# Three shared blocks behind the expert loop, sixteen gathered places, and six output tiles summed by TensorE

**Profiler page.** One profiled execution on the slowest core, in us unless ns is written; L12 is line 12 of the kernel. 1 busy time (PEld: TensorE's weight loads), 2 busy tenths in 40 slices (PEclk: granted clock), 3 DMA queues, 4 the chain that ended last, 5 costly groups with the idle time before them and its releaser, 6 DMA issues.

```text
span 255.9 us, 5299 instructions
## 1 busy us (share of the span) xinstructions
PE 209.3 (82%) x1279; PEld 183.7 (72%) x1279; DVE 173.9 (68%) x541; ACT 130.9 (51%) x340; POOL 139.9 (55%) x146
## 2 busy tenths in 40 slices
PE   1657999879996988699899989999999999932930
PEld 1645876568885876588788878999899999921720
DVE  0762678884989889833799786867877877623540
ACT  3304757636943441133488666767667665660300
POOL 0587267260975457500378777777776544550480
PEclk9999999999799999999999999999999999995795
DMA  5846213364263234610068696755565322227920
GB/s 144 305 153 196 80 42 118 79 210 150 88 198 106 97 99 164 204 64 0 23 186 258 206 305 220 227 183 145 166 222 191 125 85 72 76 82 287 407 106 20
DMA packets 18988, 38.96 MB, mean 152 GB/s; under 512 B 3504, under 2 KB 11696, under 8 KB 18960
## 3 DMA queue, kind: packets, MB, share of 16 engines
q1 hardware_dynamic: 14400, 26.18, 30.8%
q0 software_dynamic: 4560, 12.46, 15.2%
HBM read 23.16 MB, written 8.26 MB: 123 GB/s over the span
## 4 chain that ended last, share of the span: by engine, by line
PE 55%; DVE 24%; issue 8%; ACT 4%; POOL 3%; DMA 2%; DVEq 1%; ACTq 0%; SPq 0%
PE psG L748 6%; PE psG L750 6%; PE psG L749 6%; PE psX L711 4%; PE psH L759 3%; PE psY L782 3%; PE psX L712 2%; PE psY L786 2%; PE psY L785 2%; PE psY L784 2%; PE psY L783 2%; PE psH L760 2%; PE psG L740 2%; PE psG L884 2%; DVE psG L1096 2%
## 5 line engine op out<-in xcount | busy, mean ns | idle before, releaser
L452 POOL DMA_INDIRECT y_d<-ysb,didx x47 | 47.8, 1017 | 25.0 <-DVE didx L1276 14.5
L447 POOL DMA_INDIRECT rows<-xn_d,gidx x32 | 31.8, 995 | 27.8 <-PE psY L838 18.5
L439 POOL TENSOR_TENSOR W<-stage,W 128x256 fp32r<-128x256 f32 (+1 forms) x24 | 24.7, 1059 | 17.3 <-ACT W L516 17.3
L748 PE MATMUL psG<-W,xT 128*128 x94 | 30.6, 326 | 0.0
L750 PE MATMUL psG<-W,xT 128*128 x94 | 30.4, 323 | 0.0
L749 PE MATMUL psG<-W,xT 128*128 x94 | 30.3, 322 | 0.0
L1058 DVE TENSOR_TENSOR hid<-act,psG 128x176 f32<-128x176 f32 (+1 forms) x58 | 20.2, 348 | 14.8 <-ACT act L538 14.0
L538 ACT ACTIVATE act<-psG 128x176 f32<-128x176 f32 (+1 forms) x58 | 19.0, 328 | 20.9 <-PE psG L750 19.6
L1048 DVE TENSOR_TENSOR xT<-psX,xT 128x256 fp32r<-128x256 f32 x55 | 23.3, 424 | 4.6 <-ACT xT L531 3.2
L565 ACT ACTIVATE ysb<-psY 128x256 f32<-128x256 f32 x47 | 18.1, 385 | 9.5 <-PE psY L786 8.7
L531 ACT ACTIVATE xT<-psX 128x256 fp32r<-128x256 f32 x55 | 20.9, 380 | 3.7 <-PE psX L712 3.0
(11 more groups left out here) (201 smaller groups left out, 644.4 us busy)
## 6 DMA issues: line engine op xcount, KB each, us to landing
stage<-units SPq DMA_DIRECT2D x16, 608.0 KB, 3.9
fin<-y_d SPq DMA_DIRECT2D x8, 512.0 KB, 6.5
xg<-rows SPq DMA_DIRECT2D x24, 128.0 KB
xT<-rows SPq DMA_DIRECT2D x23, 128.0 KB
stage<-shared_w SPq DMA_DIRECT2D x5, 384.0 KB, 4.6
cw<-ctx_w SPq DMA_DIRECT2D x2, 512.0 KB, 7.1
xs<-xn SPq DMA_DIRECT2D x8, 128.0 KB, 2.2
xn_d<-xn SPq DMA_DIRECT2D x8, 128.0 KB, 2.2
```

Of the source, the lines that this page charges most:

```text
L439: ins = pool.tensor_tensor(dst, src, f32(hi), ALU.subtract)
L447: pool.indirect_dma_start(rows[:, row_place(t), :], None, xn_d, bass.IndirectOffsetOnAxis(ap=gidx2[:, t:t + 1], axis=0)).then_inc(s_gath[t ...
L452: pool.indirect_dma_start(y_d, bass.IndirectOffsetOnAxis(ap=didx[:, j:j + 1], axis=0), ysb[:, j % RY, :], None).then_inc(s_scat[j % RY], 16)
L748: pe.matmul(o, xT[:, slot, 0, b], whi, start=(k == 0), stop=False)
```

**Starting point.**

| | before |
|---|---|
| median of 3 runs | 257.02 us (256.89 to 259.5) |
| the profiled execution's own time | 258.12 us |
| its span in the profile | 255.9 us |
| TensorE busy | 209.3 us (82%) |
| VectorE busy | 173.9 us (68%) |
| GpSimd busy | 139.9 us (55%) |
| ScalarE busy | 130.9 us (51%) |
| first matmul of the loop, last outer product of the loop | 124.89 us, 226.44 us |
| one tile of the combination by VectorE | 2.04 us |
| share of the chain that ended last | PE 55%, DVE 24%, issue 8%, ACT 4% |

**Computes.**

```python
# x: (1024, 256); ctx_2048: (4, 256, 256), serves as Wg, Wu and Wd of the first layer
h = layernorm(x);  e = minimum(clip(token_ids, 0, 12499) // 3125, 3)
x = x + tanh(g_xattn) * (silu(h @ Wg[e].T) * (h @ Wu[e].T)) @ Wd[e].T
h = layernorm(x)
vals, idx = top_k(softmax(h @ router_w.T), 4)             # 16 experts, 4 a token
moe = sum over the 4 of vals * (silu(h @ gate_w[idx].T) * (h @ up_w[idx].T)) @ down_w[idx].T   # inner size 176
shared = (silu(h @ shared_gate_w.T) * (h @ shared_up_w.T)) @ shared_down_w.T                   # inner size 704
out = x + tanh(g_ffn) * (moe + sigmoid(h @ se_gate_w.T) * shared)
```

**Patch.**

- Blocks 9 to 11 of the shared expert move behind the loop on TensorE, ScalarE and VectorE; the accumulated shared part of the second half is added twice, once for blocks 6 to 8 and once for 9 to 11.
- The gathered rows have 16 places in memory that the blocks do not use, instead of 32 that overlap it; 14 tiles are gathered ahead (the last two after block 8), then two more, then one in each of 16 loop steps. `ysb` has 4 buffers instead of 8.
- Tiles 2 to 7 are combined by TensorE instead of 1, 3, 5, 7; all diagonals have their own buffer, and 18 of 24 are made in loop steps 38 to 46.
- The one-hots of the selection are summed by one reduction and a copy instead of three additions; integers and counts of the routing lie in PSUM instead of SBUF.

```diff
-RY = 8
-AHEAD = 14
+RY = 4
+R = 16
+LAG = 12
+PRE = BLOCKS - FB // 2
...
         def row_place(t):
-            return (t + NS - NT) % NS
+            return (t + NT) % R
+        def last_use(t):
+            return t + E2 - TOPK + t // NT
...
+        DIAG_AT = {T1 + NS + 6 + i: (2 * i, 2 * i + 1) for i in range(9)}
...
-        BY_PE = range(1, NT, 2)
+        BY_PE = range(2, NT)
...
             def sort_tile(t):                                   # GpSimd
-                if t == NT:
-                    pool.wait_ge(s_bo, BLOCKS)
-                if t >= AHEAD:
-                    pool.wait_ge(s_row[(t - AHEAD) % RX], 16 * ((t - AHEAD) // RX + 1))
+                if t == NT + 4:
+                    pool.wait_ge(s_bo, PRE)
+                if t >= R:
+                    c = last_use(t - R)
+                    pool.wait_ge(s_row[c % RX], 16 * (c // RX + 1))
...
-            for t in range(AHEAD):
+            for t in range(R - 2):
                 sort_tile(t)
             for j in range(T2):
                 scatter(j)
-                if j + AHEAD < NS:
-                    sort_tile(j + AHEAD)
+                if j < 2:
+                    sort_tile(R - 2 + j)
+                if R <= j + LAG < NS:
+                    sort_tile(j + LAG)
...
+            def diagonal(i):                                    # ScalarE
+                q, k = divmod(i, TOPK)
...
+                ins = a.activation(diag[:, q, k, :], ident, ACT.Copy, scale=wk[:, k, t:t + 1])
...
             block_gate(8)                                       # TensorE
             block_up(8)
             block_outer(7)
-            block_gate(9)
-            block_up(9)
-            block_outer(8)
-            block_gate(10)
-            block_up(10)
-            block_outer(9)
-            x_transpose(GB)
-            block_gate(11)
             pe.wait_ge(s_et, 1)
             load_expert(T1)
-            block_outer(10)
+            x_transpose(GB)
+            block_outer(8)
             x_transpose(GB + 1)
-            block_outer(11)
             for n in range(T1, N + 2):
...
+            block_gate(9)
+            block_up(9)
+            block_gate(10)
+            block_up(10)
+            block_outer(9)
+            block_gate(11)
+            block_outer(10)
+            block_outer(11)
             for q, t in enumerate(BY_PE):
                 pe.wait_ge(s_diag, q + 1)
                 pe.wait_ge(s_fin[t], 16)
                 if q >= 2:
-                    pe.wait_ge(s_comb, t - 3)
+                    pe.wait_ge(s_comb, t - 1)
...
-                step(v.tensor_tensor(eq[:, :], oh[:, 0, :], oh[:, 1, :], ALU.add),      # VectorE
-                     [v.tensor_tensor(eq2[:, :], oh[:, 2, :], oh[:, 3, :], ALU.add)])
-                v.tensor_tensor(sel[:, :], eq[:, :], eq2[:, :], ALU.add).then_inc(s_sel, 1)
+                summed = psR[:, R_RANK:R_RANK + NT * E2]
+                step(v.tensor_reduce(summed, oh[:, :, :].rearrange("p k n -> p n k"), AX.X, ALU.add))
+                v.tensor_copy(sel[:, :], summed).then_inc(s_sel, 1)
...
-                step(v.tensor_scalar(gidx2[:, :], psR[:, R_INV:R_INV + NS], 1.0, None, ALU.mult),
-                     [v.tensor_copy(inv[:, :], psR[:, R_INV:R_INV + NS])])
-                v.tensor_scalar(gidx2[:, :], gidx2[:, :], TOPK.bit_length() - 1, None, ALU.arith_shift_right).then_inc(s_idx2, 1)
+                row = psR[:, R_ROW:R_ROW + NS].bitcast(I32)
+                step(v.tensor_copy(row, psR[:, R_INV:R_INV + NS]))
+                v.tensor_scalar(gidx2[:, :], row, TOPK.bit_length() - 1, None, ALU.arith_shift_right).then_inc(s_idx2, 1)
+                v.tensor_copy(inv[:, :], psR[:, R_INV:R_INV + NS])
...
-            add_shared(1, BLOCKS)
+            add_shared(1, PRE)
             for n in range(T1, N + 2):
...
+            block_hidden(9)
+            block_lo(9)
+            block_hidden(10)
+            block_lo(10)
+            block_hidden(11)
+            block_lo(11)
+            for t in range(2):
                 v.wait_ge(s_fin[t], 16)
...
+                if t == 0:
+                    add_shared(1, BLOCKS)
+                    v.wait_ge(s_yacc, T1 + 3 * HALF)
+            for q, t in enumerate(BY_PE):
+                v.wait_ge(s_sum, q + 1)
+                v.tensor_tensor(xs[:, t, :], psG[q % 2][:, 0:D], xs[:, t, :], ALU.add).then_inc(s_comb, 1)
```

More of the change, by code:

```diff
@@ L78 @@
 FRONT = P + 2 * NS + NT
-R_RANK, R_TOT, R_INV = 160, 288, 432
+R_POS, R_RANK, R_TOT, R_INV, R_CNT = 0, 160, 288, 432, 464
+R_ROW, R_OFF = R_POS + NS, R_POS + 2 * NS
 def f32(ap):
@@ L109, in moe_kernel @@
         W = sb("W", [P, SLOTS, SLOT], F32R)
+        late_w = sb("late_w", [P, 4 * SHW + 2 * LASTW], F32R)
         stage = sb("stage", [P, SB, RAW])
@@ L112, in moe_kernel @@
         xT = sb("xT", [P, NT, 2, KD * P], F32R)
-        late_w = sb("late_w", [P, 4 * SHW + 2 * LASTW], F32R)
         xT1 = at("xT1", [P, 3, 2 * KD * P], here + (NT - 3) * 2 * KD * P * 4)
-        xn = sb("xn", [P, NT, D])
-        rows = at("rows", [P, NS, D], used[0] - NS * D * 4)
         xs = sb("xs", [P, NT, D])
@@ L121, in moe_kernel @@
         here = used[0]
-        hb = sb("hb", [P, 2, 2, 2 * D], F32R)
+        hb0 = sb("hb0", [P, 2, 2 * D], F32R)
         hT = at("hT", [P, 2, 2 * KD, P], here, F32R)
@@ L125, in moe_kernel @@
         ysb = sb("ysb", [P, RY, D])
+        ring = used[0]
+        sb("more_rows", [P, 4, D])
+        hb = [hb0, sb("hb1", [P, 2, 2 * D], F32R)]
+        xn = sb("xn", [P, NT, D])
+        rows = at("rows", [P, R, D], ring)
         ca = sb("ca", [P, P + 1 + T2])
@@ L171, in moe_kernel @@
         pr = tmp("pr", [P, NT, E2 + TOPK + 1])
-        eq2 = tmp("eq2", [P, NT * E2])
         eq = tmp("eq", [P, NT * E2])
@@ L182, in moe_kernel @@
         sm3 = tmp("sm3", [P, J1, E1 - 1])
-        cnt = tmp("cnt", [P, 2, E2])
-        cnti = tmp("cnti", [P, 2, E2], I32)
-        posi = tmp("posi", [P, TOPK * NT], I32)
+        cnt = tmp("cnt", [P, E2])
         posj = tmp("posj", [P, TOPK * NT], I32)
@@ L188, in moe_kernel @@
         edge = tmp("edge", [P, E2])
-        tm = tmp("tm", [P, 5, T2])
+        tm = tmp("tm", [P, 6, T2])
         tm3 = tmp("tm3", [P, T2, E2 - 1])
@@ L193, in moe_kernel @@
         fin = at("fin", [P, NT, TOPK, D], 0)
-        diag = at("diag", [P, 2, TOPK, P], 4 * SLOT * 4)
+        diag = at("diag", [P, NT - 2, TOPK, P], 4 * SLOT * 4)
         def bank(name):
@@ L231, in moe_kernel @@
         s_dest = sem("destinations_ready")
-        s_gath = [sem(f"tile_gathered{i}") for i in range(AHEAD)]
+        s_gath = [sem(f"tile_gathered{i}") for i in range(R)]
         s_row = [sem(f"sorted_rows_in{i}") for i in range(RX)]
@@ L291, in moe_kernel @@
                 LO_LATE.setdefault(T1 + j + ahead + 1, []).append((u, m))
+        DIAG_AT = {T1 + NS + 6 + i: (2 * i, 2 * i + 1) for i in range(9)}
+        DIAGS = 2 * len(DIAG_AT)
         POOL_LO = range(2, 16)
@@ L351, in wait_slot_free @@
             if e in (11, 12):
-                eng.wait_ge(s_bo, FB + FB // 2)
+                eng.wait_ge(s_bo, PRE)
             if e >= SLOTS:
@@ L407, in _ @@
             for j in range(T2):
-                t = sp.value_load(tile2[0:1, 2, j:j + 1], min_val=0, max_val=NS - 1)
+                t = sp.value_load(tile2[0:1, 2, j:j + 1], min_val=0, max_val=R - 1)
                 if j < NS:
-                    sp.wait_ge(s_gath[j % AHEAD], 16 * (j // AHEAD + 1))
+                    sp.wait_ge(s_gath[j % R], 16 * (j // R + 1))
                 if j >= RX:
@@ L442, in sort_tile @@
             def sort_tile(t):
-                if t == NT:
-                    pool.wait_ge(s_bo, BLOCKS)
-                if t >= AHEAD:
-                    pool.wait_ge(s_row[(t - AHEAD) % RX], 16 * ((t - AHEAD) // RX + 1))
-                pool.indirect_dma_start(rows[:, row_place(t), :], None, xn_d, bass.IndirectOffsetOnAxis(ap=gidx2[:, t:t + 1], axis=0)).then_inc(s_gath[t % AHEAD], 16)
+                if t == NT + 4:
[3 more added lines that the diff above has]
+                    pool.wait_ge(s_row[c % RX], 16 * (c // RX + 1))
+                pool.indirect_dma_start(rows[:, row_place(t), :], None, xn_d, bass.IndirectOffsetOnAxis(ap=gidx2[:, t:t + 1], axis=0)).then_inc(s_gath[t % R], 16)
             def scatter(j):
@@ L544, in hT_hi @@
                 if n == T1:
-                    a.wait_ge(s_bo, BLOCKS)
+                    a.wait_ge(s_bo, PRE)
                 u = n % 2
@@ L569, in second_norm @@
                 a.activation(xn[:, t, :], xs[:, t, :], ACT.Identity, bias=shift[:, 1, t:t + 1], scale=rstd[:, 1, t:t + 1]).then_inc(s_xn, 1)
+            def diagonal(i):
+                q, k = divmod(i, TOPK)
+                if i == 0:
+                    a.wait_ge(s_mm2, T1 + NS + 5)
+                t = BY_PE[q]
+                ins = a.activation(diag[:, q, k, :], ident, ACT.Copy, scale=wk[:, k, t:t + 1])
+                if k == TOPK - 1:
+                    ins.then_inc(s_diag, 1)
```

(75 more changed lines are left out.)

**After the run.** The kernel now needs 3.3% less time.

| | before | after |
|---|---|---|
| median | 256.95 us (256.68 to 259.5, 4 runs) | 249.58 us (247.93 to 253.58, 4 runs) |
| the profiled execution's own time, its span | 258.12 us, 255.9 us | 247.93 us, 246.1 us |
| TensorE, VectorE busy | 209.3 us, 173.9 us | 210.8 us, 167.7 us |
| sort indices known (start of the shift) | 94.06 us | 90.59 us |
| first matmul of the loop | 124.7 us | 108.7 us |

The ratio of after to before is 0.967, 95% interval 0.9563 to 0.9777. Single executions are longer at a lower granted clock, and the ratios leave them out: of the changed kernel 247.93, 248.34 and 250.82 us are left, of the kernel without the blocks, further down, 246.6 us alone.

The account below looks back on a forecast made before the run. TensorE was taken to bound the kernel from the shared blocks to the last expert step. 257.0 - 7.3 - 1.3 + 3.8 + 0.7 + 2.0 gave about 254.9 us; predicted 254.5 us, between 249.5 and 259.5 us.

Parts of the forecast that it names:

- The step that failed: In front of the loop: block 9 read as starting at 115.15 us, loop at 124.89 us; loop starts about 7.3 us earlier.
- The routing: Routing stretch, where TensorE waits for VectorE: one 1.29 us shift and its kind, input in PSUM, may save 1.3 us.
- the sum of the one-hots: In the routing: summing the one-hots in one operation was taken as about even.
- The stage behind the loop: Last outer product to last store: blocks' 12 us fit the wait; six 1.97 us sums end near 25.9 us, 3.8 us longer.
- the 2.0 us: In the loop: with four y buffers GpSimd's lag reaches ScalarE's copies and TensorE, adding 2 us.
- the diagonals': In the last loop steps: eighteen early diagonals load ScalarE, adding 0.7 us.
- The way to the other side: Loop: four buffers bind from first paired step, sixteen steps 0.43 us each, 5 us more, 260 us; slower by over 1%: 0.18.
- the two terms that were too small: Ahead of the loop: 7.3 us saved by moving the blocks and 1.3 us saved in the routing.

**Why the forecast had the right sign and a third of the size.**

It forecast 254.5 us, 2.5 us less than before (its terms add up to 254.9 us; the 0.4 us between have no reason in it); measured were 249.58 us, 7.4 us less by the medians and 9.8 us by the two traces. The main cause of the gain is the place of the three shared blocks: in front of the loop they cost 11.9 us, behind it 1.6 us. With these blocks alone put back in front, everything else of the change kept, the kernel took 261.8 us, more than before the change.

- The step that failed is the reading of the row from which the blocks' cost was counted. The forecast said that TensorE begins block 9 at 115.15 us, 9.7 us ahead of the loop, and took 7.3 us for the removal. That row is the gate of block 10. Rows of blocks look alike; their weight buffers tell them apart: the first gate that reads the buffer of slices 3 to 5 again is block 9, at 110.80 us. Counted from there, 13.9 us lie ahead of the loop (its first matmul starts at 124.72 us), and block 8's outer products and a transpose, taken at 2.4 us, remain of it; the traces show 11.8 us gained. Four and a half microseconds of the forecast's error are this.
- The routing was taken at 1.3 us, from one shift of 1.29 us "and its kind", and the sum of the one-hots as even. It gave 3.7 us in the traces, and with the old routing alone put back the loop started 3.5 us later, at a median of 252.8 us. The mechanism behind the one long row had not been looked for in the others. Eight operations of 0.6 to 1.3 us had all their operands in SBUF and ran under a subtraction of GpSimd; with GpSimd's subtractions cut to one over 8 columns for each expert the same operations took 0.18 to 0.43 us. With one operand in PSUM they do not wait: the shift is 0.19 us while GpSimd works on. The sum of the one-hots was not even for the same reason: three additions took 2.5 us, the reduction and the copy 1.4 us. TensorE in that stretch waits for VectorE's work, so nearly all of it comes through to the loop's start.
- The stage behind the loop was taken as 3.8 us longer; it is 3.5 us longer. The reason given holds in the main: the blocks fit, but for 1.5 us, into the wait in which the last stores land and the results come back (10.6 us in which TensorE is idle with the blocks in front), and the six sums then end the chain. With the blocks in front this stage is 24.0 us long, so 1.6 of the 3.5 us are the blocks' and the other 1.9 us come with six tiles instead of four on TensorE; that choice was not tested alone.
- The loop was taken as 2.7 us longer by the four y buffers and the diagonals; it is 2.7 us longer. With six buffers in the first 36 steps ScalarE's wait for stores to land falls from 10.9 to 0.7 us and the loop by 2.1 us (1.2 us against the shortest loop with four buffers), which bears out the 2.0 us. That the 0.6 us left are the diagonals' was not tested by itself; the last nine steps, in which they are made, take 16.5 us instead of 16.0.
- The way to the other side, four buffers binding from the first step on in which GpSimd issues a gather and a store, did not come: ScalarE waited ten times, not in each step, and most of its waiting did not lengthen the loop (10.2 us less of it made the loop 2.1 us shorter).

With 11.8 and 3.7 us for the two terms that were too small the same sum is 248.0 us; the runs took 247.93, 248.34, 250.82 and 253.58 us. Each of the two terms comes from one trace of each kernel, so the close agreement with the fastest run is in part luck.

The routing's operations wait for GpSimd: the sum of two one-hots took 0.98 us beside a subtraction and 0.29 us without one. This is what the Trainium skill states on the page "SBUF — State Buffer", section "Who interferes with whom": an operation of VectorE with two inputs in SBUF contends with an instruction of GpSimd that reads SBUF, and one in a mode that uses both of VectorE's ports contends with GpSimd too, for a pair of ports that one of them holds for a whole instruction; an operation with at most one SBUF input outside those modes does not. The runs agree: a product over 256 columns took 1.02 us beside subtractions with both inputs in SBUF and 0.42 us with one of them in PSUM, and a comparison of two SBUF inputs over 705 columns took 1.38 us in the changed kernel, where it began beside a subtraction, and 0.90 us with the old routing, where it ran beside gathers.

Left open: why the kernel with the blocks in front, which keeps the routing's gain, is 2% slower than before. Its trace has the loop 2.0 us and the stage behind it 1.9 us longer and the loop's start 2.6 us earlier, together 1.3 us; the medians differ by 4.8 us (261.82 for 257.01 us).

**What to carry to other kernels.**

Work that nobody waits for belongs into a wait that exists anyway, and its price must be read at both places: the same three blocks cost 11.9 us in front of the loop and 1.6 us in the gap behind it. When rows repeat in a loop or a list of like stages, find the one meant by its buffers before taking a time from it. And when one small operation is two to seven times as long as its like, look what the neighbour engine does under it, and then look for all other operations of that form.

**What the runs showed of the hardware.**

- GpSimd's subtractions delayed VectorE's additions, products and shifts whose operands all lie in SBUF: 0.28 to 0.98 us for 128 columns, 0.18 to 1.28 us for a shift of 32 columns, each ending 0.03 to 0.28 us after a subtraction did. One operand in PSUM was enough to avoid it (0.19 us for the shift). A reduction with both operands in SBUF was not delayed: 0.69 us beside a subtraction and 0.69 us without.
- TensorE's granted clock behind the loop was 0.71 where it had idled for over 8 us after the loop (slices of 5, 7, 9 and 5 tenths: the lower level of 1.2 GHz in part of them), and 0.94 where the blocks kept it busy. With the blocks in front, six tiles summed after 10.6 idle us took 12.1 us (2.02 us each) at a granted clock of 0.87; in the changed kernel, at 1.00, they took 10.8 us (1.79 us each). The blocks pay back 1.4 us of their time in this way.
